# Value and output projections of seven head pairs: from three fp32r products each to one fp32 product

### Which function is being tuned?

```python
x = x + cross_attention(layernorm(x), ctx, mask, Wq, Wk, Wv, Wo)   # the change acts here
x = x + state_space_block(layernorm(x), ...)
x = x + mixture_of_experts(layernorm(x), ...)

def cross_attention(text, ctx, mask, Wq, Wk, Wv, Wo):   # text (2, 128, 256), ctx (2, 2048, 128)
    q = (text @ Wq)            # 16 heads of 128
    k, v = ctx @ Wk, ctx @ Wv  # 8 heads of 128, each shared by 2 query heads
    attn = softmax(where(mask, q @ k.T / sqrt(128), -inf))
    return (attn @ v).reshape(T, 16 * 128) @ Wo
```

### What was edited?

For the first seven pairs `project_v` and `project_out` multiply the loaded weights and the fp32 operand directly, as one fp32 product each (one for the values of both heads, two for the output). The splits of these operands are gone: on POOL `split_wvo` and `low_outT`, on ACT `high_outT`, on DVE `low_v`; ACT copies the value product to `vT` (fp32) where it cast it to `v_hi`. `wvo_sb` has two buffers. The first two loads of `wvo` are issued at the start; load i waits for the output projection of pair i-2, where it waited for the split of pair i-1. The loads of `wqk` stand behind these waits in the same queue. The diff, cut to its core:

```diff
-        wvo_sb = a_sb("wvo_sb", [P, WVO])
-        wvo_hi = a_sb("wvo_hi", [P, 2, WVO], F32R)
-        wvo_lo = a_sb("wvo_lo", [P, 2, WVO], F32R)
+        wvo_sb = a_sb("wvo_sb", [P, 2, WVO])
...
             sp.dma_start(ctx_raw[:], ctx.rearrange("(n p) v -> p n v", p=P)).then_inc(ctx_in, 16)
-            sp.dma_start(wvo_sb[:], wvo[0]).then_inc(wvo_in, 16)
+            for i in range(2):
+                sp.dma_start(wvo_sb[:, i], wvo[i]).then_inc(wvo_in[i], 16)
...
                 if 2 <= i < LAST:
                     sp.wait_ge(qk_ps, i)
                     sp.dma_start(wqk_sb[:, (i + 1) % 2], wqk[i + 1]).then_inc(wqk_in[(i + 1) % 2], 16)
-                sp.wait_ge(wvo_split, i)
-                sp.dma_start(wvo_sb[:], wvo[i]).then_inc(wvo_in, 16)
+                if i >= 2:
+                    sp.wait_ge(y_ps, i - 1)
+                    sp.dma_start(wvo_sb[:, i % 2], wvo[i]).then_inc(wvo_in[i % 2], 16)
...
-            def split_wvo(i):
-
-                pool.wait_ge(wvo_in, 16 * i + 16)
-                if i >= 2:
-                    pool.wait_ge(y_ps, i - 1)
-                pool.tensor_tensor(wvo_hi[:, i % 2], wvo_sb[:], zero[:].broadcast_to([P, WVO]), ALU.add).then_inc(wvo_high, 1)
-                pool.wait_ge(wvo_high, i + 1)
-                pool.tensor_tensor(wvo_lo[:, i % 2], wvo_sb[:], wvo_hi[:, i % 2].bitcast(F32), ALU.subtract).then_inc(wvo_split, 1)
-
-            def low_outT(s):
-                pool.wait_ge(outThi_ok, s + 1)
-                pool.tensor_tensor(outT_lo[:], outT[:], outT_hi[:].bitcast(F32), ALU.subtract).then_inc(outT_ok, 1)
...
-            def split_products(dst, w_hi, w_lo, x_hi, x_lo, begins, ends):
-                nc.tensor.matmul(dst, w_hi, x_hi, start=begins, stop=False)
-                nc.tensor.matmul(dst, w_hi, x_lo, start=False, stop=False)
-                return nc.tensor.matmul(dst, w_lo, x_hi, start=False, stop=ends)
...
             def project_v(s):
 
-                pe.wait_ge(outT_ok, s + 1)
-                pe.wait_ge(wvo_split, s + 1)
+                pe.wait_ge(pv_read, s + 1)
+                pe.wait_ge(wvo_in[s % 2], 16 * (s // 2 + 1))
                 if s >= 1:
                     pe.wait_ge(y_read, s)
-                split_products(misc_ps[:, 0:2 * P], wvo_hi[:, s % 2, 0:P], wvo_lo[:, s % 2, 0:P], outT_hi[:], outT_lo[:],
-                               True, True).then_inc(v_ps, 1)
+                nc.tensor.matmul(misc_ps[:, 0:2 * P], wvo_sb[:, s % 2, 0:P], outT[:], start=True, stop=True).then_inc(v_ps, 1)
 
             def project_out(s):
                 pe.wait_ge(v_ok, s + 1)
                 for h in range(2):
                     ts, ws = slice(h * P, (h + 1) * P), slice(P + h * D, P + (h + 1) * D)
-                    last = split_products(misc_ps[:, h * D:(h + 1) * D], v_hi[:, ts], v_lo[:, ts],
-                                          wvo_hi[:, s % 2, ws], wvo_lo[:, s % 2, ws], True, True)
+                    last = nc.tensor.matmul(misc_ps[:, h * D:(h + 1) * D], vT[:, ts], wvo_sb[:, s % 2, ws], start=True, stop=True)
                 last.then_inc(y_ps, 1)
...
-            def high_outT(s):
-
-                act.wait_ge(pv_read, s + 1)
-                if s >= 1:
-                    act.wait_ge(v_ps, s)
-                nc.scalar.copy(outT_hi[:], outT[:]).then_inc(outThi_ok, 1)
-
-            def high_v(s):
+            def take_v(s):
 
                 act.wait_ge(v_ps, s + 1)
                 if s >= 1:
                     act.wait_ge(y_ps, s)
-                nc.scalar.copy(v_hi[:], misc_ps[:, 0:2 * P]).then_inc(vhi_ok, 1)
+                nc.scalar.copy(vT[:], misc_ps[:, 0:2 * P]).then_inc(v_ok, 1)
...
                 dve.wait_ge(pv, s + 1)
                 if s >= 1:
-                    dve.wait_ge(outT_ok, s)
+                    dve.wait_ge(v_ps, s)
                 nc.vector.tensor_reduce(outT[:], pv_bank(s).rearrange("p (z t) -> p t z", z=2), AX_X, ALU.add).then_inc(pv_read, 1)
-
-            def low_v(s):
-                low_copy(v_lo[:], misc_ps[:, 0:2 * P], v_hi[:], vhi_ok, s + 1, v_ok)
```

More of the change, by code:

```diff
@@ L129, in cross_attention_ssm_moe @@
         outT = a_sb("outT", [P, 2 * P])
[L130 to L133, removed]
+        vT = a_sb("vT", [P, 2 * P])
         wv_last = a_sb("wv_last", [P, P])
@@ L213, in cross_attention_ssm_moe @@
         ctxT_in = [sem(f"ctxT_in{h}") for h in range(2)]
-        ctx_in, wvo_in = sem("ctx_in"), sem("wvo_in")
+        ctx_in, wvo_in = sem("ctx_in"), [sem(f"wvo_in{buf}") for buf in range(2)]
         wqk_in = [sem(f"wqk_in{buf}") for buf in range(2)]
@@ L221, in cross_attention_ssm_moe @@
         ctxT_low2 = sem("ctxT_low2")
-        wvo_high, wvo_split = sem("wvo_high"), sem("wvo_split")
         bn_done, mv_ok, var_ok, rstd_ok, xn_ok = (sem(n) for n in ("bn_done", "mv_ok", "var_ok", "rstd_ok", "xn_ok"))
@@ L230, in cross_attention_ssm_moe @@
         turned, turned_hi, turned_lo = sem("turned"), sem("turned_hi"), sem("turned_lo")
-        pv, pv_read, outThi_ok, outT_ok = sem("pv"), sem("pv_read"), sem("outThi_ok"), sem("outT_ok")
-        v_ps, vhi_ok, v_ok, y_ps, y_read, y_ok = (sem(n) for n in ("v_ps", "vhi_ok", "v_ok", "y_ps", "y_read", "y_ok"))
+        pv, pv_read = sem("pv"), sem("pv_read")
+        v_ps, v_ok, y_ps, y_read, y_ok = (sem(n) for n in ("v_ps", "v_ok", "y_ps", "y_read", "y_ok"))
         recips, base_ok = sem("recips"), sem("base_ok")
@@ L361, in _ @@
             for i in range(NKV):
-                if 2 <= i:
-                    low_outT(i - 2)
                 if 3 <= i:
@@ L373, in _ @@
                         pool.tensor_scalar(wout[:, j], wout[:, j], normw[:, j:j + 1], 1.0, ALU.mult, ALU.mult).then_inc(wout_ok, 1)
-                if 1 <= i:
-                    split_wvo(i - 1)
-            low_outT(LAST - 1)
             add_y(LAST - 2)
@@ L495, in fold_wvo @@
                 pe.wait_ge(wv_in, 16)
-                pe.wait_ge(wvo_in, 16 * NKV)
+                pe.wait_ge(wvo_in[LAST % 2], 16 * (LAST // 2 + 1))
                 pe.wait_ge(masked, 4 * (NU - 1) + 3)
-                nc.tensor.matmul(sc_ps[:, 2], wv_last[:], wvo_sb[:, P:], start=True, stop=True).then_inc(wvo_fold_ps, 1)
+                nc.tensor.matmul(sc_ps[:, 2], wv_last[:], wvo_sb[:, LAST % 2, P:], start=True, stop=True).then_inc(wvo_fold_ps, 1)
             def last_out(h):
@@ L854, in _ @@
                 elif u == 0:
-                    if i >= 2:
-                        high_outT(i - 2)
                     if n > 0:
@@ L861, in _ @@
                     if i >= 2:
-                        high_v(i - 2)
+                        take_v(i - 2)
                     if n > 0:
@@ L880, in _ @@
                     exponentials(n)
-                    if i == LAST:
-                        high_outT(LAST - 1)
                     if i >= 2:
@@ L886, in _ @@
             high_probs(NU - 1, 1)
-            high_v(LAST - 1)
+            take_v(LAST - 1)
             act.wait_ge(wvo_fold_ps, 1)
@@ L1073, in _ @@
                         low_probs(n - 1, 2)
-                        if i >= 2:
-                            low_v(i - 2)
                         low_probs(n - 1, 3)
@@ L1094, in _ @@
             low_probs(NU - 1, 1)
-            low_v(LAST - 1)
             low_probs(NU - 1, 2)
```

### What did one profiled run look like?

How to read it: one execution, slowest core, us unless ns; L and a number is a source line. 1 busy time by engine, 2 the same in 40 slices (tenths; PEclk the granted TensorE clock), 3 DMA queues, 4 the chain that set the end, 5 groups by cost and what they waited for, 6 DMA issues and landing times.

```text
span 183.6 us, 3111 instructions; the slowest of 8 cores (180.9 to 183.6 us)
## 1 busy us (share of the span) xinstructions
PE 172.7 (94%) x1146; PEld 147.0 (80%) x1146; DVE 117.9 (64%) x383; ACT 102.9 (56%) x183; POOL 56.3 (31%) x71
## 2 busy tenths in 40 slices
PE   5689999999999999999999999999999999989773
PEld 4578888888888988898898888988889898966441
DVE  0267897669496758757793968487685545863441
ACT  2351778374658556584747485656739430775540
POOL 2165997216003600640091028005502231041000
PEclk9999999999999999999999999999999999999999
DMA  4999189931300030030004000200102960000000
GB/s 137 210 219 275 38 269 395 399 153 38 110 0 2 19 128 0 0 111 37 0 0 143 4 2 0 71 0 4 62 9 66 341 285 0 4 0 0 0 4 7
DMA packets 5263, 16.25 MB, mean 88 GB/s; under 512 B 608, under 2 KB 1664, under 8 KB 4864
## 3 DMA queue, kind: packets, MB, share of 16 engines
q1 hardware_dynamic: 5104, 15.72, 26.6%
q10 hardware_dynamic: 144, 0.33, 0.5%
HBM read 16.02 MB, written 0.03 MB: 87 GB/s over the span
## 4 chain that ended last, share of the span: by engine, by line
PE 84%; DMA 5%; DVE 4%; issue 3%; ACT 1%; POOL 1%; SPq 0%; POOLq 0%; DVEq 0%
PE tr_ps L453 15%; PE pv_ps L466 14%; PE sc_ps L439 9%; PE sc_ps L440 8%; PE sc_ps L443 8%; PE pv_ps L472 7%; DMA ctxT_raw<-in_ctx_t 5%; PE misc_ps L421 3%; PE sc_ps L466 2%; PE misc_ps L428 2%; PE sc_ps L667 2%; PE sc_ps L760 2%; PE misc_ps L403 1%; PE misc_ps L404 1%; PE misc_ps L402 1%
## 5 line engine op out<-in xcount | busy, mean ns | idle before, releaser
L772 ACT CAST pt<-tr_ps 128x512 fp32r<-128x512 f32 x64 | 36.7, 589 | 45.4 <-PE tr_ps L453 45.4
L1007 DVE TENSOR_TENSOR pt<-tr_ps,pt 128x512 fp32r<-128x512 f32 x64 | 43.3, 688 | 16.7 <-ACT pt L772 16.7
L996 DVE CUSTOM_DVE_ANT_0 probs<-sc_ps,pen 128x512 f32<-128x512 f32 x64 | 43.2, 686 | 16.8 <-issue 16.8
L466 PE MATMUL pv_ps<-pt,ctx_hi 128*128 128x512 f32 x112 | 43.9, 418 | 0.0
L453 PE MATMUL tr_ps<-ident,probs 128*128 128x128 f32 x256 | 37.4, 273 | 0.1
L453 PEld LDWEIGHTS tr_ps<-ident,probs 128*128 128x128 f32 x256 | 30.6, 140 | 6.1 <-issue 1.0
L777 ACT ACTIVATE probs<-probs,nmax 128x2048 f32<-128x2048 f32 x16 | 32.2, 2010 | 4.6 <-DVE nmax L1001 4.1
L472 PE MATMUL pv_ps<-pt,ctx_lo 128*128 128x256 f32 x112 | 31.3, 280 | 0.0
L439 PE MATMUL sc_ps<-ctxT_hi,qk_hi 128*128 128x512 f32 x64 | 29.3, 457 | 0.7 <-ACT qk_hi L812 0.7
L332 POOL TENSOR_TENSOR outT_lo<-outT,outT_hi 128x256 fp32r<-128x256 f32 x7 | 5.1, 731 | 78.2 <-ACT outT_hi L785 78.2
L440 PE MATMUL sc_ps<-ctxT_lo,qk_hi 128*128 128x512 f32 x64 | 25.8, 403 | 0.0
(11 more groups left out here) (214 smaller groups left out, 230.0 us busy)
## 6 DMA issues: line engine op xcount, KB each, us to landing
w_sb<-in_w SPq DMA_DIRECT2D x1, 3072.0 KB, 12.5
w_sb<-in_w SPq DMA_DIRECT2D x1, 2992.0 KB, 22.9
wvo_sb<-in_wvo SPq DMA_DIRECT2D x8, 320.0 KB, 2.9
wqk_sb<-in_wqk SPq DMA_DIRECT2D x7, 320.0 KB, 4.1
win<-in_win_t SPq DMA_DIRECT2D x1, 1288.0 KB, 16.3
ctxT_raw<-in_ctx_t SPq DMA_DIRECT2D x2, 512.0 KB, 8.0
wout<-in_wout_t SPq DMA_DIRECT2D x1, 512.0 KB, 12.1
wqk_sb<-in_wqk ACTq DMA_DIRECT2D x1, 320.0 KB, 4.5
```

What stands on the lines that cost most here:

```text
L466: nc.tensor.matmul(pv_bank(s).rearrange("p (z h t) -> p z h t", z=2, h=2)[:, :, heads], ctx_hi[:, t], pt[s % 2][:, t].rearrange("p (z h t) ...
L772: nc.scalar.copy(pt[(m // 2) % 2][:, 4 * g:4 * g + 4, c:c + P], tr_ps[:, g % 2].rearrange("p (s t) -> p s t", s=4)).then_inc(turned_hi, 1)
L996: nc.vector.tensor_tensor_reduce(probs[:, n % 2, js], sc_ps[:, j], pen[:, js], SCALE, -3e38, ALU.add, ALU.max, mx[:, n % 2, j:j + 1]).then ...
L1007: nc.vector.tensor_tensor(buf[:, t4, 2 * P + c:3 * P + c], tr_ps[:, g % 2].rearrange("p (s t) -> p s t", s=4), buf[:, t4, c:c + P].bitcast ...
```

### How long did it take before?

| | before |
|---|---|
| time, median of 3 runs | 184.9 us (184.49 to 185.75) |
| profiled execution, slowest core | span 183.6 us (all cores 180.9 to 183.6) |
| PE busy | 172.7 us, 94% |
| DVE busy | 117.9 us, 64% |
| ACT busy | 102.9 us, 56% |
| POOL busy | 56.3 us, 31% |
| granted TensorE clock, mean by core | 0.998 to 1.000 |

### What was expected?

TensorE was taken to bound the kernel at full clock: 184.9 us before, plus 1.5 for fp32 products, minus 0.1 for gaps given back, makes 186.3 us, range 185.2 to 187.5.

### Did it help?

Change in run time: +1.4%.

| | before | after |
|---|---|---|
| time, median | 185.32 us (4 runs, 184.49 to 186.66) | 187.94 us (4 runs, 187.03 to 188.61) |
| ratio to before | | 1.0135, 95% interval 1.0089 to 1.0181 |
| span of the profiled execution | 183.6 us | 186.8 us |
| PE / DVE / ACT / POOL busy | 172.7 / 117.9 / 102.9 / 56.3 us | 174.2 / 115.7 / 100.7 / 31.3 us |

The change costs 2.6 us. The other engines have less to do, POOL by 25 us, and the time is longer all the same. Two cores were equally slow after the change, 2 and 6, with a span of 186.8 us each. From the page, which is core 2's: PE's busy time, the chain that ended last by engine, and the loads of the two kinds of weights.

A forecast was written before the change was run, and what follows sets the result against it.

The forecast's parts named there:

- main term: Value and output products of the first seven pairs: plain fp32 adds 0.21 us a pair, 1.5 us over seven.
- TensorE sets the pace and the products cost 1.5 us: First seven pairs: TensorE is 84% of the chain; three products a pair take 1.29 us instead of 1.08, 1.5 us in all.
- the splits taken off POOL, ACT and DVE give back next to nothing: Attention pairs: these engines are off the chain, so removing their splits returns 0 to 0.3 us of gaps in all.
- The way to a faster kernel that the prediction named: Transposes' two buffers: if TensorE's small waits behind ACT and DVE pace, 0.39 us a pair returns, 2.7 in all: 183.7 us.
- the loads behind their new wait fit in: Query projection's weight load, behind the new wait and a 320 KB load: 4.1 us to landing fits about 7 us.
- the early and late cores behave alike: Unstated in the prediction: its sum uses one landing time for the load and has no term for differences between cores.

### Why was the prediction right in its main term and still fell short?

Forecast were 186.3 us, 1.4 above before, with a range of 185.2 to 187.5 us, and measured 187.94 us, 2.6 us above. The direction was right and the time lay outside the range. The 2.6 us come from two costs on TensorE's path: plain fp32 products that take longer than the three fp32r matmuls they replace (1.3 to 1.6 us), and a load of weights that the change issues so late that TensorE stands still 1.57 and 1.85 us for it on the two slowest cores. With the products changed alone the kernel ran at 1.011 times before (1.007 to 1.016), with the load delayed alone at 1.013 (1.006 to 1.020), and with the change whole but for this late load at 1.005 (1.002 to 1.009). These are ratios of the slowest core, and which core that is differs from execution to execution, so the two costs alone need not add up to the whole.

The average over cores does add up. In every kernel about a quarter to a third of the cores had a mean granted clock of 0.979 to 0.991 and a span 1.0 to 1.4 us longer than the others. Over the cores with a clock of at least 0.997, in all executions together, the average span was 181.96 us before. It was 1.3 us longer with the change whole but for the late load, 1.4 us with the products changed alone, 1.4 us with the whole change and the 3 MB load held back so that nothing disturbed the small one, 0.6 us with the load delayed alone, and 2.0 us with the whole change. The last two come from four executions each, with a standard error of 0.3 and 0.2 us. The gap in the changed kernel, averaged over the eight cores of the profiled execution, is 0.66 us, and the granted clock reads 1.00 all through it on the two slowest cores. It costs more in the time of the kernel because it falls on the cores that are late already.

**That TensorE sets the pace and the products cost 1.5 us: right.** The prediction read 0.12 us for an fp32r matmul of 256 columns and 0.43 us for an fp32 product from distances between starts, so 0.36 against 0.43 us a product and 0.21 us a pair. After the change two products took 0.86 us, and a pair 0.2 us more. Over six steps between output projections, the kernel before took 91.48 us on its slowest core and the two kernels with fp32 products whose last load was early enough took 92.68 to 92.84 us on all cores. The Trainium skill, "FP8 and Floating Point Precision", says under TensorE Precision Notes that a true fp32 product is four passes through the array; the trace roughly agrees, as 0.43 us is 3.6 times the 0.12 us of one fp32r matmul of that size. In these two kernels and the one with the 3 MB load held back the ratios were 1.005, 1.011 and 1.008, and 1.008 lies in all three intervals. What sets them apart is most likely the slowest core of each execution, and not the change: over the average of cores they agree within 0.1 us, as above, and in the run at 1.011 the slowest core had a mean granted clock of 0.979 to 0.991 in five of six executions, against 13 of 23 before.

**That the splits taken off POOL, ACT and DVE give back next to nothing: right.** With the fp32 products and all splits still made, the stretch from the first to the seventh output projection took 92.71 us on the slowest core; with the splits gone and the last load early, 92.80 us. The way to a faster kernel that the prediction named, 2.7 us back through the transposes' buffers, did not exist: in the kernel before TensorE was busy for 105.5 of the 106 us from 50 to 156 us and waited for none of those engines between 55 and 150 us.

**That the loads behind their new wait fit in: the step that failed.** The prediction priced one of the loads that the new wait moves, that of the query and key weights, with half a pair before its use, and that one did fit: it landed in 3.9 us and TensorE did not wait for it. It did not ask the same of the load that stands on the very line that was changed, in its last turn. The eighth pair's weights are not used two pairs later like all others: they are folded about 3 us after the load can now be issued. In the prediction's sum this wait stands at nothing. The load took 2.6 to 2.9 us on the four cores where nothing held it up, which just does. But right behind it each core issues a load of 3 MB, and on the later core of every couple of neighbours the small load took 3.6 to 4.9 us and TensorE stood still for 0.5 to 1.85 us. With the 3 MB load held back until the fold was done, and the late issue kept, the small one landed in 2.6 to 3.0 us on all cores, at most 0.2 us of the wait was left, and the ratio was 1.008 (1.005 to 1.011) instead of 1.0135 (1.009 to 1.018). The missing term was 1.8 and 2.1 us on the two slowest cores, by which their last step between output projections (9.52 and 9.80 us) exceeded the 7.72 us of a core that does not wait, and with it the sum would have been about 188.

**That the early and late cores behave alike: a silent assumption that failed too.** The median time of such a load on the page, 2.9 us before, is mostly that of loads issued with no 3 MB load near them. The metric is the slowest core, and the slowest are those that are late already (cores 2 and 6 had their first output projection at 55.5 and 55.3 us, the others at 52.7 to 54.4 us; before the change it was 55.5 and 55.0 us against 52.9 to 54.4 us). If the cores begin together, they issue this load when the neighbour's 3 MB are already moving. The Trainium skill, "HBM Reference", Specifications (TRN2), says that two NeuronCores of a domain share its bandwidth. The trace agrees in the pattern: with the 3 MB loads behind it, all four earlier cores had their small load in 2.6 to 2.9 us and all four later ones in 3.6 to 4.9 us. Which of the shared parts is the slow one, no run shows.

### What carries over to other kernels?

When a buffer's release moves later, go through every use of that buffer and price the one with the shortest distance from release to use. It is often the last turn of a loop, where the pattern changes. Price the load by what else is in flight at that moment on this core and on its neighbour, and on the latest core, since here a small load beside bulk loads took up to 1.7 times as long (4.9 us against 2.9). And where TensorE paces a stretch, as it did here, operand splits on idle engines cost nothing: leaving them out did not pay for 0.07 us more on TensorE per product.

### What did the runs show of the hardware that was not expected?

- A load of 320 KB took 2.6 to 3.0 us on the earlier of two neighbouring cores and 3.5 to 4.9 us on the later one, when each issued a 3 MB load behind it. It was always the later one that paid: in the changed kernel on all four such couples, and again on all four in the kernel before with this load delayed (2.8 against 4.4, 3.0 against 3.5, 2.8 against 4.4, 3.0 against 4.8 us). The least of these delays do not stand out: with only a second 320 KB load behind it, such a load took 2.5 to 3.8 us in the middle of the attention of the changed kernel.
- The core's own 3 MB load is issued 0.37 us behind the small one, and the four earlier cores, with the same order of issue, show no delay from it. No run held back the neighbour's load alone.
- After a wait of TensorE of 1.3 to 1.8 us, 12 to 14 us into the program, score matmuls (fp32r, 512 columns) on two cores started 0.43 us apart instead of 0.23, for about 7 matmuls. The same two cores had about 9 such matmuls in the kernel before. The recorded clock was lower on one of these four only.
- Removing 24 us of work from POOL and about 5 us from ACT and DVE together left the time from the first to the seventh output projection the same within 0.1 us (92.71 and 92.80 us).
